# Layer-norm scaling on POOL as two wide tensor operations, padded score matmuls, and a new head and tail in a two-layer transformer kernel

### What does this kernel compute?

```python
def ffn(x):                       # per layer, x is (8, 512, 128)
    x_prev = shift_by_one_token(x)
    xr = mu_r * x + (1.0 - mu_r) * x_prev
    xk = mu_k * x + (1.0 - mu_k) * x_prev
    r = sigmoid(xr @ W_r.T)
    return r * (square(relu(xk @ W_k.T)) @ W_v.T)

x = x + attn_a(layernorm(x))      # causal softmax(q k) v, then the output weights
x = x + ffn(layernorm(x))
x = x + attn_b(layernorm(x))      # the same with rotated q and k
x = x + ffn(layernorm(x))
```

### What was edited?

POOL's normalisation of a unit was four `tensor_scalar` operations, one for each tile of 128 tokens (subtract the mean, multiply by the reciprocal deviation). Now it is one subtraction over all four tiles (`centre`), with the means spread by a broadcast, and one product in place (`scale`), with the reciprocal deviations spread likewise. The subtraction doesn't wait for the reciprocal deviation. In slot 1 both stand ahead of the mask that stood ahead of the normalisation before. VectorE does the first unit's first and the last unit's second normalisation, the first unit's remainders (`first_rest`) and the last unit's last addition, in halves that are stored one by one.

The transposes of the coming unit (`xn_t`) go from step 3 of slot 1, ahead of the transposed maxima, to step 6, behind them, and ScalarE's copy with them; `fr`, `vproj` and `attn_t` move by a step or two. VectorE's statistics stand one or two steps earlier, and its first rotation four. Masks of POOL move by a step.

The rows of the maxima go from 48 to 50 in each half of 64 rows to 61 to 63. Pass 1 now contracts 61 rows and pass 2 64; the rows between are zero on the query side. In the head, x of the first unit comes in four loads, the parts of q are sent before those of k are done, ScalarE runs one Exp before anything else, and the large memsets come behind the first statistics (a wait for them, `operands_set`, is added to the first users). The diff is cut to these parts; slots 2 and 3 of POOL's list change only by a step in the places of the masks.

```diff
 STEPS = P1_UNITS
 ROUNDS = [
-    [(3, "vproj", 0, 0), (4, "max_t", -1, 3), (6, "attn_t", -2, 0), (10, "oproj", -2, 0)],
-    [(3, "xn_t", 2, 0), (4, "max_t", 0, 0), (9, "fx_t", -2, 0), (11, "fk", -2, 0)],
-    [(3, "fr", -2, 0), (4, "max_t", 0, 1), (8, "fv", -2, 0), (11, "qproj", 2, 0)],
+    [(2, "vproj", 0, 0), (4, "max_t", -1, 3), (8, "attn_t", -2, 0), (10, "oproj", -2, 0)],
+    [(4, "max_t", 0, 0), (6, "xn_t", 2, 0), (9, "fx_t", -2, 0), (11, "fk", -2, 0)],
+    [(1, "fr", -2, 0), (4, "max_t", 0, 1), (8, "fv", -2, 0), (11, "qproj", 2, 0)],
     [(2, "onat", -1, 0), (4, "max_t", 0, 2), (7, "onat", -1, 1), (10, "kproj", 2, 0)],
 ]
...
-            load_x(0, x_in[0])
+            for t in range(TILES):
+                sp.dma_start(x_sb[:, t * DM:(t + 1) * DM], xr[0][:, t, :]).then_inc(x_tile[t], 16)
...
-                sp.wait_ge(part0, due(sp, (v + 1) * 2))
-                sp.wait_ge(part1, due(sp, (v + 1) * 2))
-                sp.wait_ge(part2, due(sp, (v + 1) * 2))
                 for g in range(GROUPS):
                     sp.wait_ge(aug_in[g], due(sp, (v - 1) * 32))
-                for side, t0, n, part, step in TERM_RUNS:
+                for at, (side, t0, n, part, step) in enumerate(TERM_RUNS):
+                    if at % PARTS == 0:
+                        sp.wait_ge(part0, v * 2 + side + 1)
+                        sp.wait_ge(part1, v * 2 + side + 1)
+                        sp.wait_ge(part2, v * 2 + side + 1)
                     src = parts[:, part, side, :].unsqueeze(1).broadcast_to([P, n, SEQ]) if step == 0 \
                         else parts[:, part:part + n, side, :]
...
             orr = out_d.rearrange("b (t p) d -> b p t d", p=P)
-            for b in range(BATCH):
+            for b in range(BATCH - 1):
                 sp.wait_ge(x_ready, 2 * BATCH + b + 1)
                 sp.dma_start(orr[b], x_sb[:, b * SEQ:(b + 1) * SEQ].rearrange("p (t d) -> p t d", d=DM)).then_inc(out_done, 16)
-            sp.wait_ge(out_done, 16 * BATCH)
+            b = BATCH - 1
+            for n in range(2):
+                sp.wait_ge(x_half, n + 1)
+                at = b * SEQ + n * (SEQ // 2)
+                sp.dma_start(orr[b][:, 2 * n:2 * n + 2, :],
+                             x_sb[:, at:at + SEQ // 2].rearrange("p (t d) -> p t d", d=DM)).then_inc(out_done, 16)
...
                     row, pair = HALF * (j % 2), 2 * g + j // 2
-                    last = pe.matmul(out[:, n_, :], aug[row:row + TERM_ROWS, 0, pair, qt * P:(qt + 1) * P],
-                                     aug[row:row + TERM_ROWS, 1, pair, 0:length], start=True, stop=True)
+                    last = pe.matmul(out[:, n_, :], aug[row:row + MAX_ROW, 0, pair, qt * P:(qt + 1) * P],
+                                     aug[row:row + MAX_ROW, 1, pair, 0:length], start=True, stop=True)
                 last.then_inc(p1_full, 1)
...
                     last = pe.matmul(p2[:, i % RING, m * width:(m + 1) * width],
-                                     aug[row:row + AUG_ROWS, 1, pair, kt * P:(kt + 1) * P],
-                                     aug[row:row + AUG_ROWS, 0, pair, kt * P:SEQ], start=True, stop=True)
+                                     aug[row:row + HALF, 1, pair, kt * P:(kt + 1) * P],
+                                     aug[row:row + HALF, 0, pair, kt * P:SEQ], start=True, stop=True)
                 last.then_inc(p2_full, 1)
...
         def _(act):
+            act.wait_ge(warm_set, 1)
+            act.activation(warm[:, 1:2], warm[:, 0:1], ACT.Exp)
...
+                            if i == 2:
                                 take(u, "vproj", 0)
                             if i == 4:
                                 take(u - 1, "max_t", 3)
-                            if i == 6:
+                            if i == 7:
                                 take(u - 2, "attn_t", 0)
                             if i == 10:
                                 out_copy(u - 1, 1)
                         if s == 1:
-                            if i == 1:
+                            if i == 2:
                                 cast_part(u + 1, 0, 0)
-                                cast_part(u + 1, 0, 1)
-                            if i == 2:
-                                take(u + 2, "xn_t", 0)
                             if i == 4:
                                 take(u, "max_t", 0)
+                                cast_part(u + 1, 0, 1)
+                            if i == 6:
+                                take(u + 2, "xn_t", 0)
                             if i == 8:
                                 take(u - 2, "fx_t", 0)
                                 cast_part(u + 1, 1, 0)
-                            if i == 10:
+                            if i == 11:
                                 cast_part(u + 1, 1, 1)
                         if s == 2:
...
                     .then_inc(taken["onat"], 1)
+            def normalise(v, which, x, t):
+
+                if not active(v) or (v, which) not in ((0, 0), (UNITS - 1, 1)):
+                    return
+                if t == 0:
+                    dve.wait_ge(ln_rstd[which], v + 1)
+                    dve.wait_ge(made["fx_t" if which else "xn_t"], v)
+                tile = slice(t * P, (t + 1) * P)
+                dve.tensor_scalar(xn[which][:, tile], x[:, tile], mv[which][:, t, 0:1], rstd[which][:, t:t + 1],
+                                  ALU.subtract, ALU.mult).then_inc(ln_done[which], 1)
+
+            def first_normalise(v, t):
+
+                if active(v):
+                    normalise(v, 0, x_at(v), t)
+
+            def first_rest(v, k, side):
+
+                if v != 0:
+                    return
+                half = slice(side * SEQ, (side + 1) * SEQ)
+                dve.wait_ge((part0, part1)[k], due(dve, v * 2 + (side + 1)))
+                if k == 0:
+                    dve.tensor_tensor(qk_rest[:, half], qk_rot[:, half], parts[:, 0, side, :], ALU.subtract).then_inc(rest0, 1)
+                else:
+                    dve.tensor_tensor(parts[:, 2, side, :], qk_rest[:, half], parts[:, 1, side, :],
+                                       ALU.subtract).then_inc(part2, 1)
+
             def add_attn(v):
                 if not active(v):
                     return
...
                                          op0=ALU.add, op1=ALU.mult).then_inc(taken["fv"], 1)
+                if v == UNITS - 1:
+                    dve.wait_ge(taken["fv"], UNITS)
+                    for n in range(2):
+                        half = slice(n * (SEQ // 2), (n + 1) * (SEQ // 2))
+                        dve.tensor_tensor(x_at(v + BATCH)[:, half], gated[:, half], x_mid[:, half], ALU.add).then_inc(x_half, 1)
...
                         if s == 0:
-                            if i == 4:
+                            if i == 2:
                                 mean_var(u + 2, 0)
                             if i == 7:
                                 rotate_cos(u + 1, 1)
+                                first_normalise(u + 2, 0)
+                                first_normalise(u + 2, 1)
+                                first_normalise(u + 2, 2)
+                                first_normalise(u + 2, 3)
                         if s == 1:
+                            if i == 0:
+                                add_attn(u - 2)
                             if i == 1:
-                                add_attn(u - 2)
-                            if i == 2:
                                 stats(u - 2, 1, x_mid, 0)
                                 stats(u - 2, 1, x_mid, 1)
                                 stats(u - 2, 1, x_mid, 2)
                                 stats(u - 2, 1, x_mid, 3)
-                            if i == 3:
+                            if i == 2:
                                 mean_var(u - 2, 1)
+                            if i == 5:
+                                first_rest(u + 1, 0, 0)
+                            if i == 6:
+                                normalise(u - 2, 1, x_mid, 0)
+                                normalise(u - 2, 1, x_mid, 1)
+                                normalise(u - 2, 1, x_mid, 2)
+                                normalise(u - 2, 1, x_mid, 3)
+                            if i == 8:
+                                first_rest(u + 1, 0, 1)
+                            if i == 9:
+                                first_rest(u + 1, 1, 0)
                         if s == 2:
+                            if i == 0:
+                                first_rest(u + 1, 1, 1)
                             if i == 8:
                                 use_gate(u - 2)
                         if s == 3:
+                            if i == 1:
+                                rotate_cos(u + 2, 0)
                             if i == 2:
                                 divide(u - 1, 0)
-                            if i == 5:
-                                rotate_cos(u + 2, 0)
...
```

(138 more changed lines are left out.)

3 lines of the change are left out of this document (1 added, 2 removed).

### What did one profiled run look like?

How to read it: one execution, slowest core, us unless ns; L and a number is a source line. 1 busy time by engine, 2 the same in 40 slices (tenths; PEclk the granted TensorE clock), 3 DMA queues, 4 the chain that set the end, 5 groups by cost and what they waited for, 6 DMA issues and landing times.

```text
span 779.3 us, 16852 instructions
## 1 busy us (share of the span) xinstructions
PE 665.1 (85%) x5440; PEld 300.7 (39%) x5440; DVE 530.1 (68%) x2427; ACT 498.3 (64%) x1073; POOL 499.1 (64%) x829
## 2 busy tenths in 40 slices
PE   2489898989898998979797997979799798989855
PEld 0123343434343444434343443434344343434333
DVE  3187785968678695959587694867769486777220
ACT  1247876877777786767576675767677586666710
POOL 7254757485857667685948768495786848554522
PEclk9999998999899999999798897979999797999975
DMA  6422313113131313223132322303232221310200
GB/s 199 141 77 70 124 43 112 55 51 116 41 106 44 123 44 124 70 94 80 43 103 70 124 70 94 77 25 124 69 124 71 94 76 46 104 42 24 83 13 13
DMA packets 52375, 62.36 MB, mean 80 GB/s; under 512 B 5056, under 2 KB 38720, under 8 KB 52160
## 3 DMA queue, kind: packets, MB, share of 16 engines
q1 hardware_dynamic: 52288, 61.30, 26.9%
HBM read 29.03 MB, written 27.26 MB: 72 GB/s over the span
## 4 chain that ended last, share of the span: by engine, by line
PE 52%; DVE 16%; POOL 15%; issue 6%; SPq 4%; ACT 4%; DMA 4%; POOLq 0%; ACTq 0%; DVEq 0%
PE pv L378 12%; PE p L346 10%; DVE spill L683 9%; POOL xn L878 7%; PE shared L450 7%; PE p L362 5%; PE shared L406 4%; PE shared L458 4%; SPq L298 3%; DMA aug<-nmax_t 3%; POOL rstd L869 2%; PE shared L411 2%; PE shared L443 2%; PE shared L465 2%; DVE bn L698 2%
## 5 line engine op out<-in xcount | busy, mean ns | idle before, releaser
L683 DVE CUSTOM_DVE_ANT_0 spill<-p,causal 128x128 bf16<-128x128 f32 (+3 forms) x1024 | 443.0, 485 | 183.2 <-PE p L346 180.7
L531 ACT ACTIVATE probs<-p 128x512 f32<-128x512 f32 (+2 forms) x768 | 364.3, 525 | 81.1 <-PE p L362 76.2
L346 PE MATMUL p<-aug 48*128 48x128 bf16 (+3 forms) x1024 | 242.3, 323 | 16.5 <-DMA aug<-terms 8.7
L362 PE MATMUL p<-aug 51*128 51x512 bf16 (+3 forms) x1024 | 235.4, 319 | 7.3 <-DMA aug<-nmax_t 6.3
L858 POOL TENSOR_SCALAR_AFFINE_SELECT probs<-probs 128x512 f32<-128x512 f32 x256 | 161.2, 637 | 97.4 <-ACT probs L531 97.3
L378 PE MATMUL pv<-probs,v_aug 128*32 128x512 f32 (+3 forms) x2048 | 198.0, 460 | 0.0
L346 PEld LDWEIGHTS p<-aug 48*128 48x128 bf16 x1024 | 71.6, 97 | 206.6 <-DVE rmax L683 123.4
L683 DVE DVE_READ_ACCUMULATOR2_ANT rmax<- 128x1 f32 x1024 | 84.5, 83 | 0.0
L362 PEld LDWEIGHTS p<-aug 51*128 51x128 bf16 x1024 | 72.8, 97 | 25.7 <-DMA aug<-nmax_t 10.8
L378 PEld LDWEIGHTS pv<-probs,v_aug 128*32 128x32 f32 x2048 | 41.2, 110 | 56.7 <-issue 48.1
L450 PE MATMUL shared<-fx,w_mix 128*128 128x512 f32 x64 | 52.3, 965 | 3.9 <-ACT fx L584 3.0
(11 more groups left out here) (65 smaller groups left out, 694.5 us busy)
## 6 DMA issues: line engine op xcount, KB each, us to landing
aug<-terms SPq DMA_DIRECT2D x128, 192.0 KB, 3.5
terms<-parts SPq DMA_DIRECT2D x32, 384.0 KB, 3.1
terms<-parts SPq DMA_DIRECT2D x32, 256.0 KB, 3.2
terms<-parts SPq DMA_DIRECT2D x32, 128.0 KB, 3.1
aug<-nmax_t SPq DMA_DIRECT2D x256, 3.0 KB
qk_sw<-qk SPq DMA_DIRECT2D x16, 256.0 KB, 3.7
x_sb<-in_x SPq DMA_DIRECT2D x8, 256.0 KB, 5.8
out<-x_sb SPq DMA_DIRECT2D x8, 256.0 KB, 3.0
```

What stands on the lines that cost most here:

```text
L346: last = pe.matmul(out[:, n_, :], aug[row:row + TERM_ROWS, 0, pair, qt * P:(qt + 1) * P], aug[row:row + TERM_ROWS, 1, pair, 0:length], sta ...
L362: last = pe.matmul(p2[:, i % RING, m * width:(m + 1) * width], aug[row:row + AUG_ROWS, 1, pair, kt * P:(kt + 1) * P], aug[row:row + AUG_RO ...
L531: act.activation(dst, src, ACT.Exp).then_inc(exp_done, 1)
L683: last = dve.tensor_tensor_reduce(out=spill[:, g % 2, GH * P * (qt * (qt + 1) // 2) + j * length:GH * P * (qt * (qt + 1) // 2) + (j + 1) * ...
```

### How long did it take before?

| what | before |
| --- | --- |
| time, median of 3 (lowest to highest) | 785.2 us (781.47 to 786.5) |
| the profiled execution: its time, its span | 781.0 us, 779.3 us |
| busy share of the span: PE, DVE, ACT, POOL | 85%, 68%, 64%, 64% |
| mean granted TensorE clock, share of full | 0.919 |
| the chain that ended last: PE, DVE, POOL | 52%, 16%, 15% |
| first pass-1 score matmul starts | 36.74 us |
| last pair of projections of unit 15 starts (L465) | 773.27 us |
| DVE's wait for pass 1 (L683), in all and longest | 180.7 us, 16.8 us |
| DVE add of 128 x 512 float32 (L739) | 684 ns |

### Faster or slower?

Change in run time: -5.8%.

The changed kernel takes 738.4 us (median of 4, 737.3 to 739.3), against 783.3 us for the kernel before, measured beside it: a ratio of 0.9425, 95% interval 0.938 to 0.9469. The forecast was 727 us within 692 to 772. The profiled execution took 738.12 us, with a span of 736.2 us and a mean granted clock of 0.950 (0.919 before). Slow executions (two of the kernel before, and one of 1769 us of the experiment with the old rounds, which is the one that its profile shows) are left out of all ratios.

What follows compares the result with a forecast made beforehand. TensorE bounds the steady passes, with one wait on POOL per pass and half clock after. Layer two 32 us, layer one 16, head 6 and tail 4 sum to 58 us, giving 727 us, range 692 to 772.

Steps and rivals of the forecast that it cites:

- the clock behind each wait: Layer two: each pass loses about 3.5 us waiting and 4 us to the clock; 4 us of it taken back.
- The price of a wide operation: POOL's normalisation: four operations take 3.18 us; two of 128 x 512, at the 1.158 us subtraction's price, take 2.3 us.
- The way to slower: On POOL: broadcast operand doubles the 1.158 us, 4.6 us a normalisation, about 825 us; slower by over 1% 0.07.
- The size of the gain in a pass: Layer two gains 4 us a pass, times 8, 32 us; layer one 2 us, times 8, 16 us.
- The term of layer two: Of about 3.5 us waiting and 4 us clock loss per layer-two pass, 4 us taken back, times 8, 32 us.
- The forecast's 92% busy: Steady passes: TensorE bounds them, 92% busy, but stands still once a pass while POOL works, then runs at half clock.
- Moving the coming unit's transposes behind the maxima: Layer two: with xn_t behind the maxima, the bank no longer waits for ScalarE's late copy; no separate time given.
- The padded rows were given no time: Padded rows add no columns, so no time of their own; if they shorten half-clock stretches, the gain is larger.
- the mask's move: On POOL: a mask behind the normalisation and an earlier subtraction ready the feed-forward's input about 1.5 us earlier.
- the subtraction's early start: On POOL: the subtraction no longer waits for the deviation; part of the feed-forward's input coming about 1.5 us earlier.
- Head and tail: Head gains some 6 us (VectorE normalises, no table load, smaller loads); tail 4 us, where PE waits 6.86 us for POOL.

### Why the forecast held, and which of its steps did not

**The main cause is the two wide operations on POOL.** They normalise a unit in 2.08 us instead of 3.18. Put alone into the kernel before they took 23 us off (784.6 to 761.6 us); with the four old operations put back into the changed kernel, 43 of its 45 us were gone (738.4 to 781.5 us). POOL is behind the one stretch of each pass in which TensorE has nothing to do: in layer two it leads from the rotation to the split of the maxima, in layer one from the mean to the feed-forward's input. What POOL saves there, TensorE doesn't wait. That reading was the forecast's, and it holds: with the wide operations alone TensorE stood idle 15.7 us less. The forecast also had the clock behind each wait come back with it, and that holds only in part. With the wide operations alone TensorE's busy time fell by just 3.8 us, and the changed kernel without the padded rows works 661.7 us, hardly less than the 665.1 us before. So 22 of the 25.5 us that TensorE works less in the changed kernel are there only with the padded rows. With the padding in place the wide operations matter for the clock too: the four old ones cost 24.0 us of idle time and 19.6 us of busy time.

The loss in the changed kernel is larger than the gain in the kernel before. The waits show why: POOL splits the maxima behind a normalisation and, in the new list, also masks a block behind one, so that a long one delays both, and TensorE's waits go from 17.7 to 30.2 us for the maxima and from 14.2 to 29.6 us for masks. No run has the four operations in the changed kernel with POOL's old order, so how much of the 43 us belongs to that order stays open.

**The price of a wide operation.** The forecast took 1.158 us from a subtraction of the same size, 2.3 us for the two; measured were 1.04 us each. The way to slower, a spread operand at twice the price, did not come; its 825 us was also a slip, since 32 times 1.4 us on top of 785 us gives about 831.

**The size of the gain in a pass.** The forecast took back 4 us in each pass of layer two and 2 us in each of layer one, 48 us in all. Measured were 2.6 us (45.5 to 43.0) and 2.2 us (42.2 to 40.0), about 38 us over 16 passes. The term of layer two was too large, and the padding hides by how much: without the padded rows a pass of layer two took 44.4 us, so the shorter wait gave 1.1 us of the 4, and the padding 1.4. TensorE still waits 2.37 us there in each pass, because POOL splits the maxima only behind its rotation (two operations of 2.4 us), and the half clock behind it remains in part. (The forecast's 92% busy is layer one's; in layer two TensorE was 90% busy.) Moving the coming unit's transposes behind the maxima did take ScalarE's copy out of that wait; with the old rounds and ScalarE's old list put back the kernel took 745.6 us, so this part is worth about 7 us.

**The padded rows were given no time, and that was wrong.** With the rows back at 48 and 51 the changed kernel took 752.3 us instead of 738.4; with the padding alone the kernel before took 773.8 us instead of 784.2. The gain is clock. In layer two, behind the same wait of 2.4 us, TensorE stayed at 0.50 (1.2 of 2.4 GHz) for 10.2 us in seven of eight passes when its score matmuls contracted 48 and 51 rows, and for 3.4 to 6.8 us in seven of eight when they contracted 61 and 64. The columns, the number of matmuls and their order are the same. The Trainium skill's page "TensorE: Matmul & The Clock Gate", in the section "What's actually happening", says that the clock is set by how busy TensorE was of late; the fall of the clock behind each wait agrees with it. In the two kernels that differ only in rows TensorE was busy for nearly all of the half-clock stretch in both, so here it was the rows that made the difference.

**That the mask's move makes the feed-forward's input ready 1.5 us earlier was wrong.** The forecast took the mask ahead of the normalisation for part of the chain. It was not in the way: behind it POOL stood idle for 1.5 us waiting for the mean (1.77 us in the kernel before). And the subtraction's early start buys nothing, since POOL does the deviation itself and so the sum of the three is the same, 3.5 us. Moved behind, the mask became what TensorE waits for, 1.37 us in a pass of layer one. With the order of POOL's work of the kernel before put back and all else kept, the waits for masks fell from 14.2 to 0.2 us and the kernel took 725.2 us: the new order costs 13 us. So the forecast's 727 us is near what the change would give without that order, and its closeness to 738 us is luck in part: the padding's 14 us that it left out stand against a loss of 13 us that it counted as a gain and a term of layer two that was too large.

**Head and tail.** Six and four microseconds were expected. In the head the first score matmul came 2.2 us earlier (36.74 to 34.56 us). The statistics came earlier, but the two memsets that VectorE now does behind them stand ahead of its normalisation, and that took 3.46 us beside POOL's memsets, no less than POOL's own 3.12 before. So TensorE's first transposes even came later, at 12.97 us instead of 12.25. What was gained came behind them: ScalarE's table load of 1.28 us is done at the start instead of ahead of its first copy, and the first unit's parts are sent from 23.75 us instead of 26.30. The tail gained 4.6 us (41.5 to 36.9 us from the last copy but one to the end), near the forecast: TensorE waits 4.77 us for the last normalisation instead of 6.86, and the long stretch of half clock around it lasts 13.7 us instead of 20.5.

The parts don't add up: taken out one at a time, the wide operations (43), the padding (14) and the rounds (7) come to 64 us, and the list gives back 13, where the whole is 45. They act on the same waits and on the clock behind them; how they share the gain was not run.

### What carries over to other kernels?

Where one engine's work stands behind TensorE's only idle stretch of a loop, a microsecond taken off it counts there, and it can count again in the clock behind it. Before moving an operation out of the way of such a chain, look whether the engine stood idle at that place: if it did, the operation was free there, and the place behind the chain is the dear one. Matmuls that use few rows are worth trying with zero rows where the trace shows long half-clock stretches with a busy TensorE: the rows added no time at full clock here (0.39 us for 512 columns with 48 rows and with 61).

### What did the hardware show that was not expected?

Behind waits of the same length, 2.4 us, and with the same matmuls, TensorE's clock stayed at 0.50 for 10.2 us in most passes of layer two with 48 and 51 rows contracted, and for 3.4 to 6.8 us with 61 and 64. In the kernel before, behind its longer waits, zero rows alone brought six stretches of 10.2 us down to 3.4 to 6.8 us.

VectorE's normalising operation of 128 x 128 took 0.34 us in the tail and 1.3 to 1.9 us in the head, while POOL cleared memory. The two groups after, and POOL's memset beside the second:

```profile
L765 DVE TENSOR_SCALAR xn<-x_mid,mv,rstd x4: 341/342/346, 720.5 to 721.3; 128x128 f32<-128x128 f32 x4
L765 DVE TENSOR_SCALAR xn<-x_sb,mv,rstd x4: 1308/1612/1903, 9.4 to 11.1; 128x128 f32<-128x128 f32 x4
...
8.98 3.69 POOL L945 MEMSET aug<- 32x2048 f32 x2
```

(The first two lines give least, median and most ns.) The Trainium skill's page "SBUF — State Buffer", section "Who interferes with whom", says that VectorE and POOL share a pair of ports, that such an operation of VectorE can need it, and that whoever comes second is blocked. The trace agrees: the four end in pairs, at 10.9 and 12.8 us, each pair within 0.2 us behind the end of one of the two memsets. No run here took the memsets away.
